# A graph layer on Trainium2: edge attributes in two matmuls with a block-diagonal weight, and sums of m in a VectorE accumulator

## The chip, the cores and the metric

The kernel runs on one core of one Trainium2 chip. The time is device microseconds of one execution of the program on that core; the median of three executions counts. The engines are named as in the profile: PE is TensorE's matmul, PEld its weight load, DVE is VectorE, ACT is ScalarE, POOL is GpSimd and SP is SyncE. POOL issues the gathers by index, SP the plain transfers.

## What is computed

One layer of a graph network on 12,500 nodes of 128 features and 212,500 edges of 64 attributes, sorted by destination.

```python
h = jnp.maximum(_layernorm(x, axis=-1), 0.0)
# with batch = 0, so that its column and the row W1[128] add nothing
m = jnp.concatenate([h[src], 0, edge_attr], axis=1) @ W1 + b1      # (212500, 256)
m = relu(_bn(m, g1, be1))            # mean and variance over all edges
agg = segment_sum(m, dst) / maximum(cnt, 1)[:, None]
h2 = relu(_bn(jnp.concatenate([h, 0, agg], axis=1) @ W2 + b2, g2, be2))
out = x + relu(h2 @ W3 + b3)
```

The first normalization needs the mean and the mean square of m over all edges before the relu can be applied, so the edges are gone through twice.

## The kernel before

**Start.** The nodes come in 25 blocks of 512. Layernorm, a turn by PE, and h @ W1[0:128] give a table P1 of 12,500 rows of 256 floats, which goes to HBM (`P1_d`; the profile calls it P_d). The weights of the edge attributes are loaded into `W1c`, the same 64 rows twice: into partitions 0 to 63 and 64 to 127. All columns of these weights are multiplied by `sgn`, the sign of g1.

**First pass.** The 212,500 edges are 415 groups of 512 edges and one of 20, in the order of the destinations; NG is 416. A group is four tiles of 128 edges, so its m is a tile of 128 partitions by 1024 floats. Each engine has its own program, written out group by group, and semaphores join them:

- POOL (line 468) gathers the rows of P1 for each of the four tiles into slot g mod 7 of `m_s` (seven slots in `area`). Before a slot is used again it waits for two things: that the slot's old m has been written to HBM (`s_mw`), and that PE's statistics have read it (`s_st`).
- PE computes the part of the edge attributes into PSUM (`ps_m`, two buffers, line 1003): four matmuls of 64 rows of contraction and 256 columns. Tiles 0 and 1 have their attributes in the upper 64 partitions of `ea`, tiles 2 and 3 in the lower 64, and the order 0, 2, 1, 3 makes two in a row use different halves of the array's rows. Then come four one-hot matmuls that count the edges of each node (line 1011), and the statistics of the group before (`stats`, lines 969 to 972): four matmuls with 32 columns of ones, two that sum m and two that sum q = m squared, each into its own 32 partitions of `ps_tot`, over all groups.
- DVE adds PSUM and the gathered rows to m (line 736, `s_m`), and then builds the one-hot masks for the next group (`one_hot`, lines 715 and 716, eight small instructions).
- ACT squares m into `q_s` (line 532, `s_q`), which has two buffers.
- SP writes m to HBM (`m_d`, line 367) and loads `ea` for four groups at a time (line 341).
- 100 jobs of the node stage (`early_part`) are spread over the groups.

**Between the passes** DVE copies `ps_tot` to `totals` (line 753), PE picks and spreads the sums (lines 1025, 1026), and DVE works out the threshold T. **Second pass:** SP loads m again, DVE clips it (line 781), ACT and DVE build selection masks, PE sums by destination (line 1036). The **node stage** follows.

Of the kernel before, what the change touches and what calls it, by code (L numbers as in the profile page):

```python
# [8 lines left out]
P = 128  # L9
EPS = 1e-5  # L10
WIN = 128
GT = 4
GE = GT * P
EA_GROUPS = 4
EA_SLOTS = 2
M_SLOTS = 7
# [10 lines left out]
def build(nc, x, src_main, src_tail, dst_main, dst_tail, dst, ea_main, ea_tail, W1, b1, g1, be1, W2, b2, g2, be2, W3, b3, out):  # L27
# [51 lines left out]
    with ExitStack() as ctx:  # L79
# [64 lines left out]
        W1a = sb("W1a", [P, L])  # L144
        W1c = sb("W1c", [2 * EF, L])
        ea_t = sb("ea_t", [EF, TAIL])
# [45 lines left out]

        s_const = sem("s_const")
        s_w1 = sem("s_w1")
        s_w = sem("s_w")
        s_wp = sem("s_wp")
# [111 lines left out]
        def _(sp):  # L308
            for c in range(NXL):
                for b in range(c * XL, min(NB, c * XL + XL)):  # L310
                    row_tiles_dma(sp, x, x_all[:, 4 * b:4 * b + 4, :], b, True, s_x[c])
                if c == 0:
                    for d, s in [(b1_bc[:, :], b1.partition_broadcast(P)), (W1b_bc[:, :], W1[NF, :].partition_broadcast(P)),
                                 (g1_bc[:, :], g1.partition_broadcast(P)), (W1a[:, :], W1[0:NF, :]),
                                 (W1c[0:EF, :], W1[NF + 1:, :]), (W1c[EF:, :], W1[NF + 1:, :])]:
                        sp.dma_start(d, s).then_inc(s_w1, 16)
# [61 lines left out]
            for s in range(M_SLOTS):  # L378
                sp.wait_ge(s_mw[s], 16 * len(range(s, NG, M_SLOTS)))
            sp.wait_ge(s_st, NG)  # L380
            sp.wait_ge(s_q, NG)
            sp.wait_ge(s_flag, 1)
# [53 lines left out]
        def _(pool):  # L436
            pool.memset(idx[:, TCOLS - 1:], 0).then_inc(s_ei0, 1)
            pool.memset(dst_hi_i[:, TCOLS - 1:], 0).then_inc(s_ei0, 1)
            pool.memset(grp_i, 0).then_inc(s_ei0, 1)
            pool.memset(ident[:, :], 0.0).then_inc(s_const, 1)  # L440
# [21 lines left out]
            for g in range(NG):  # L462
                s, r = g % M_SLOTS, rows(g)
                if g >= M_SLOTS:
                    pool.wait_ge(s_mw[s], 16 * (g // M_SLOTS))
                    pool.wait_ge(s_st, g - M_SLOTS + 1)
                for k in range(tiles(g)):
                    pool.indirect_dma_start(  # L468
                        out=m_s[s][0:r, k * L:(k + 1) * L], out_offset=None, in_=P1_d,
                        in_offset=bass.IndirectOffsetOnAxis(ap=idx[0:r, GT * g + k:GT * g + k + 1].bitcast(U32), axis=0),  # L470
                    ).then_inc(s_gat[s][k], 16)
# [114 lines left out]
        def _(dve):  # L586
# [21 lines left out]
            def ln_scale(c):  # L608
# [4 lines left out]
                                         ALU.mult, ALU.mult).then_inc(s_lnr, 1)  # L613

            dve.memset(ln_mv[:, :, :], 0.0)
            step(dve.memset(odd[:, :], 0.0))
# [8 lines left out]
            dve.tensor_tensor(W1a[:, :], W1a[:, :], sgn[:, :], ALU.mult)  # L625
            dve.tensor_tensor(W1c[:, :], W1c[:, :], sgn[:, :], ALU.mult).then_inc(s_sgn, 1)

# [95 lines left out]
            for g in range(NG):  # L723
# [13 lines left out]
                if g + 1 < NG:  # L737
                    one_hot(g + 1)
                if g in ranges:
                    ranges[g]()  # L740
# [10 lines left out]

            dve.wait_ge(s_st, NG)
            dve.tensor_copy(totals[:, :], ps_tot).then_inc(s_tot, 1)
# [181 lines left out]
        def _(pe):  # L935
# [27 lines left out]
            def stats(g):  # L963

                pe.wait_ge(s_q, g + 1)
                r, m, q = rows(g), m_s[g % M_SLOTS], q_s[g % 2]
                last = GF - 1
                if g < GF:
                    pe.matmul(ps_tot[0:32, :], ones[:, 0:32], m[:, 0:2 * L], start=(g == 0), stop=False, skip_group_check=True)  # L969
                    pe.matmul(ps_tot[32:64, :], ones[:, 0:32], m[:, 2 * L:], start=(g == 0), stop=(g == last), skip_group_check=True)  # L970
                    pe.matmul(ps_tot[64:96, :], ones[:, 0:32], q[:, 0:2 * L], start=(g == 0), stop=False, skip_group_check=True)  # L971
                    ins = pe.matmul(ps_tot[96:128, :], ones[:, 0:32], q[:, 2 * L:], start=(g == 0), stop=(g == last), skip_group_check=True)  # L972
                else:
                    pe.matmul(ps_tot[0:32, 0:L], ones[0:r, 0:32], m[0:r, 0:L], start=False, stop=True, skip_group_check=True)
                    ins = pe.matmul(ps_tot[64:96, 0:L], ones[0:r, 0:32], q[0:r, 0:L], start=False, stop=True, skip_group_check=True)
                ins.then_inc(s_st, 1)

# [15 lines left out]
            for g in range(NG):  # L993
# [3 lines left out]
                if g < GF:  # L997
                    if g % EA_GROUPS == 0:
                        pe.wait_ge(s_ea[u % EA_SLOTS], 16 * (u // EA_SLOTS + 1))
                    ea = ea_s[u % EA_SLOTS][:, (g % EA_GROUPS) * HALF:(g % EA_GROUPS + 1) * HALF]  # L1000
                    for k in (0, 2, 1, 3):
                        lo, a = EF * (k // 2), (k % 2) * P
                        ins = pe.matmul(ps_m[g % 2][:, k * L:(k + 1) * L], ea[lo:lo + EF, a:a + P], W1c[lo:lo + EF, :],  # L1003
                                        start=True, stop=True)
                else:
                    pe.wait_ge(s_eat, 16)
                    ins = pe.matmul(ps_m[g % 2][0:r, 0:L], ea_t[:, :], W1c[0:EF, :], start=True, stop=True)
                ins.then_inc(s_eam, 1)
# [10 lines left out]
                if g in job_of:  # L1019
                    early_part(job_of[g])  # L1020
            stats(NG - 1)
            pe.wait_ge(s_tot, 1)
            pe.wait_ge(s_pick, 5)
# [98 lines left out]
```

## Time and profile before

| | |
|---|---|
| median of 3 runs | 3318.92 us (3318.72 to 3327.04) |
| profiled execution, its own time | 3319.74 us |
| span of the profiled execution | 3317.9 us |
| first gather to last gather | 104.8 to 2185.8 us |
| busy in the span | PE 77%, DVE 62%, POOL 50%, PEld 48%, ACT 37% |
| mean granted PE clock | 0.873 of full speed |

The profile takes one execution; starts are us from the start of its span. A row of the timeline has start, duration, engine, line, operation, output<-input, and in brackets how long the engine sat idle before it and what ended that. "issue" is time in which the engine waited for nothing that the profile shows. Durations of PE overlap, since matmuls are pipelined. The clock of 0.5 means 1.2 GHz and 1.0 means 2.4 GHz.

### The profile page before, as it was taken

What the parts mean: (1) busy time and instruction counts of PE and PEld (TensorE: products, weight loads), DVE (VectorE), ACT (ScalarE), POOL (GpSimd) and SP (SyncE); (2) the same over time, 40 slices, a digit from 0 to 9 for tenths busy, and PEclk for the clock granted to TensorE, in tenths of its full rate; (3) what the DMA queues carried; (4) which work ended last, traced back from release to release, by engine and by line L of the source; (5) the groups of instructions that cost most, each with busy time, mean ns of one, the idle gap of its engine ahead of it and who ended that gap; (6) DMA issues with size and microseconds to landing.
All of it is one profiled execution on the core that took longest, in us unless ns stands there. A gap on an engine that the chain in (4) does not pass through costs nothing.

```text
span 3317.9 us, 49931 instructions
## 1 busy us (share of the span) xinstructions
PE 2539.1 (77%) x16882; PEld 1607.6 (48%) x16882; DVE 2070.7 (62%) x5736; ACT 1216.2 (37%) x2394; POOL 1663.3 (50%) x1740
## 2 busy tenths in 40 slices
PE   6666676676667777666766776669999999999998
PEld 4322232233223333222322332348899999898558
DVE  7565455555555555555554554568888888887777
ACT  5222222222222222222222222247777777775006
POOL 1577777777777777777777777720000000000322
PEclk9888878888887877888778777879999999999999
DMA  8677777777777777777777777758788888787644
GB/s 248 206 247 247 241 247 245 248 248 247 246 244 249 247 244 245 245 249 243 250 247 243 247 245 245 239 193 261 259 261 265 264 261 265 249 262 255 187 144 148
DMA packets 284130, 798.42 MB, mean 241 GB/s; under 512 B 46417, under 2 KB 86653, under 8 KB 283234
## 3 DMA queue, kind: packets, MB, share of 16 engines
q1 hardware_dynamic: 201874, 571.00, 50.8%
q0 software_dynamic: 82000, 224.22, 23.0%
q8 instruction: 135, 2.21, 0.3%
q14 instruction: 121, 0.99, 0.1%
HBM read 538.93 MB, written 256.10 MB: 240 GB/s over the span
## 4 chain that ended last, share of the span: by engine, by line
POOL 43%; PE 20%; DMA 15%; issue 14%; DVE 6%; SPq 1%; ACT 1%; POOLq 0%; DVEq 0%
POOL area L468 43%; DMA area<-m_d 12%; PE psum L1036 10%; PE psum L1072 4%; DVE area L781 3%; DMA area<-P_d,edges 3%; PE psum L1086 2%; PE psum L1068 1%; PE psum L969 1%; SPq L276 1%; DVE area L736 1%; PE psum L952 1%; ACT sums L505 0%; PE psum L1011 0%; DVE area L640 0%
## 5 line engine op out<-in xcount | busy, mean ns | idle before, releaser
L468 POOL DMA_INDIRECT area<-P_d,edges x1661 | 1576.0, 949 | 599.7 <-issue 501.1
L736 DVE TENSOR_TENSOR area<-psum,area 128x1024 f32<-128x1024 f32 x416 | 507.7, 1220 | 1001.2 <-DMA area<-P_d,edges 919.5
L532 ACT ACTIVATE area<-area 128x1024 f32<-128x1024 f32 x416 | 438.9, 1055 | 1577.8 <-DVE area L736 1560.2
L1036 PE MATMUL psum<-area 128*128 128x128 f32 x6644 | 793.6, 279 | 47.9 <-DVE area L781 45.1
L1036 PEld LDWEIGHTS psum<-area 128*128 128x128 f32 x6644 | 761.1, 192 | 80.6 <-DVE area L781 76.3
L1011 PE MATMUL psum<-hot_lo,hot_hi 128*98 128x128 bf16 x1661 | 212.5, 262 | 654.6 <-DVE hot_lo L716 653.7
L1003 PE MATMUL psum<-W1c,area 64*128 64x256 f32 x3320 | 589.3, 484 | 1.2 <-DVE area L640 1.2
L781 DVE TENSOR_TENSOR area<-area,T 128x1024 f32<-128x1024 f32 x416 | 508.0, 1221 | 122.2 <-DMA area<-m_d 118.2
L1003 PEld LDWEIGHTS psum<-W1c,area 64*128 64x128 f32 x3320 | 352.9, 230 | 462.3 <-issue 362.4
L969 PE MATMUL psum<-area,ones 128*32 128x512 f32 x830 | 561.6, 766 | 0.4 <-ACT area L532 0.4
L972 PE MATMUL psum<-area,ones 128*32 128x512 f32 x830 | 562.0, 766 | 0.0
L971 PE MATMUL psum<-area,ones 128*32 128x512 f32 x830 | 561.9, 766 | 0.0
L970 PE MATMUL psum<-area,ones 128*32 128x512 f32 x830 | 561.7, 766 | 0.0
L1011 PEld LDWEIGHTS psum<-hot_lo,hot_hi 128*98 128x98 bf16 x1661 | 141.5, 148 | 848.3 <-DVE hot_lo L716 805.2
L480 POOL TENSOR_TENSOR sums<-sums,edges 128x1024 f32<-128x1024 f32 (+1 forms) x25 | 57.6, 2303 | 970.8 <-DVE sums L857 970.8
L716 DVE TENSOR_SCALAR hot_lo<-iota_b,edges 128x128 bf16<-128x128 bf16 x1661 | 442.2, 277 | 0.0
L715 DVE TENSOR_SCALAR hot_hi<-iota_b,edges 128x98 bf16<-128x98 bf16 x1661 | 437.7, 272 | 0.0
L561 ACT ACTIVATE area<-iota,edges 128x128 f32<-128x128 f32 x1246 | 403.3, 386 | 0.2 <-issue 0.2
L568 ACT ACTIVATE area<-area,ones 128x384 f32<-128x384 f32 x416 | 255.8, 615 | 221.5 <-PE psum L1036 221.3
L790 DVE TENSOR_TENSOR sums<-sums,psum 128x256 f32 x416 | 172.8, 415 | 3.4 <-PE psum L1036 3.4
L1072 PE MATMUL psum<-sums,W2s 128*128 128x512 f32 (+1 forms) x300 | 133.6, 595 | 0.0
L797 DVE TENSOR_SCALAR area<-iota,edges 128x128 f32<-128x128 f32 x415 | 116.3, 280 | 0.7 <-DVE T L773 0.7
(148 smaller groups left out, 1435.7 us busy)
## 6 DMA issues: line engine op xcount, KB each, us to landing
m_d<-area SPq DMA_DIRECT2D x415, 512.0 KB
area<-m_d SPq DMA_DIRECT2D x415, 512.0 KB, 4.5
area<-in_ea_main SPq DMA_DIRECT2D x103, 512.0 KB, 5.4
area<-P_d,edges POOLq DMA_INDIRECT x1661, 3.4
early_d<-area SPq DMA_DIRECT2D x72, 256.0 KB
P_d<-area SPq DMA_DIRECT2D x24, 512.0 KB, 2.9
edges<-cnt_d SPq DMA_DIRECT2D x48, 256.0 KB, 4.2
edges<-early_d SPq DMA_DIRECT2D x24, 512.0 KB, 4.2
```

The costliest lines, as they stand in the source:

```text
L468: pool.indirect_dma_start(out=m_s[s][0:r, k * L:(k + 1) * L], out_offset=None, in_=P1_d, in_offset=bass.IndirectOffsetOnAxis(ap=idx[0:r, G ...
L532: act.activation(q_s[g % 2][0:r, 0:w], m_s[g % M_SLOTS][0:r, 0:w], ACT.Square).then_inc(s_q, 1)
L715: dve.tensor_scalar(hot_hi[0:r, g % 2, k, 0:NH], iota_b[0:r, 0:NH], dst_hi[0:r, j:j + 1], None, ALU.is_equal)
L716: ins = dve.tensor_scalar(hot_lo[0:r, g % 2, k, :], iota_b[0:r, :], dst_lo[0:r, j:j + 1], None, ALU.is_equal)
L736: dve.tensor_tensor(m_s[s][0:r, 0:w], ps_m[g % 2][0:r, 0:w], m_s[s][0:r, 0:w], ALU.add).then_inc(s_m, 1)
L781: return dve.tensor_tensor(v, v, T[0:r, :].unsqueeze(1).to_broadcast([r, nt, L]), ALU.max)
L969: pe.matmul(ps_tot[0:32, :], ones[:, 0:32], m[:, 0:2 * L], start=(g == 0), stop=False, skip_group_check=True)
L970: pe.matmul(ps_tot[32:64, :], ones[:, 0:32], m[:, 2 * L:], start=(g == 0), stop=(g == last), skip_group_check=True)
L971: pe.matmul(ps_tot[64:96, :], ones[:, 0:32], q[:, 0:2 * L], start=(g == 0), stop=False, skip_group_check=True)
L972: ins = pe.matmul(ps_tot[96:128, :], ones[:, 0:32], q[:, 2 * L:], start=(g == 0), stop=(g == last), skip_group_check=True)
L1003: ins = pe.matmul(ps_m[g % 2][:, k * L:(k + 1) * L], ea[lo:lo + EF, a:a + P], W1c[lo:lo + EF, :], start=True, stop=True)
L1036: ins = pe.matmul(bank_ap[:, h * width:(h + 1) * width], m_s[slot][0:r, k * L + h * P:k * L + (h + 1) * P], sel_k(k)[0:r, :], start=(k == ...
```

## The change

The edge attributes of a group are laid out so that partitions 0 to 63 hold those of tiles 0 and 2 and partitions 64 to 127 those of tiles 1 and 3. `W1c` becomes a block-diagonal matrix of 128 by 512 with zeros elsewhere: POOL clears it, SP's two loads of W1c wait for that. So two matmuls of 128 rows and 512 columns replace four of 64 rows and 256 columns.

m is no longer summed by PE group by group. DVE adds each group's m into `acc`, a tile of 128 by 1024 floats that it clears at the start, after the one-hot masks of the next group; PE sums `acc` once, behind the last group (`sums_of_m`). `stats` keeps the two matmuls of q. POOL waits, before it uses a slot again, for ACT's square (`s_q`) and for DVE's accumulation (`s_acc`) in place of PE's statistics.

```diff
-        W1c = sb("W1c", [2 * EF, L])
+        W1c = sb("W1c", [2 * EF, 2 * L])
+        acc = sb("acc", [P, GT * L])
...
-                                 (W1c[0:EF, :], W1[NF + 1:, :]), (W1c[EF:, :], W1[NF + 1:, :])]:
+                                 (W1c[0:EF, 0:L], W1[NF + 1:, :]), (W1c[EF:, L:], W1[NF + 1:, :])]:
+                        if d.shape[0] == EF:
+                            sp.wait_ge(s_w0, 1)
...
+            sp.wait_ge(s_acc, NG + 1)
...
+            pool.memset(W1c[:, :], 0.0).then_inc(s_w0, 1)
...
-                    pool.wait_ge(s_st, g - M_SLOTS + 1)
+                    pool.wait_ge(s_q, g - M_SLOTS + 1)
+                    pool.wait_ge(s_acc, g - M_SLOTS + 2)
...
+            dve.memset(acc[:, :], 0.0).then_inc(s_acc, 1)
...
-            dve.tensor_tensor(W1c[:, :], W1c[:, :], sgn[:, :], ALU.mult).then_inc(s_sgn, 1)
+            both = W1c[:, :].rearrange("p (h f) -> p h f", h=2)
+            dve.tensor_tensor(both, both, sgn[:, :].unsqueeze(1).to_broadcast([P, 2, L]), ALU.mult).then_inc(s_sgn, 1)
...
+                dve.wait_ge(s_m, g + 1)
+                dve.wait_ge(s_acc, g + 1)
+                dve.tensor_tensor(acc[0:r, 0:w], acc[0:r, 0:w], m_s[s][0:r, 0:w], ALU.add).then_inc(s_acc, 1)
...
-            dve.wait_ge(s_st, NG)
+            dve.wait_ge(s_st, NG + 1)
...
-                    pe.matmul(ps_tot[0:32, :], ones[:, 0:32], m[:, 0:2 * L], start=(g == 0), stop=False, skip_group_check=True)
-                    pe.matmul(ps_tot[32:64, :], ones[:, 0:32], m[:, 2 * L:], start=(g == 0), stop=(g == last), skip_group_check=True)
...
+            def sums_of_m():
+
+                pe.wait_ge(s_acc, NG + 1)
+                for h in range(2):
+                    ins = pe.matmul(ps_tot[32 * h:32 * h + 32, :], ones[:, 0:32], acc[:, 2 * h * L:2 * (h + 1) * L],
+                                    start=True, stop=True, skip_group_check=True)
                 ins.then_inc(s_st, 1)
...
-                    for k in (0, 2, 1, 3):
-                        lo, a = EF * (k // 2), (k % 2) * P
-                        ins = pe.matmul(ps_m[g % 2][:, k * L:(k + 1) * L], ea[lo:lo + EF, a:a + P], W1c[lo:lo + EF, :],
+                    for j in range(2):
+                        ins = pe.matmul(ps_m[g % 2][:, 2 * j * L:2 * (j + 1) * L], ea[:, j * P:(j + 1) * P], W1c[:, :],
                                         start=True, stop=True)
...
             stats(NG - 1)
+            sums_of_m()
```

On PE, one group in the middle of the first pass stands like this before (statistics of the group before at the end; line 1003 is the edge attributes, 1011 the counts):

```order
L1003 MATMUL psum<-W1c,area 128x256 [waits s_m]
L1003 MATMUL psum<-W1c,area 128x256 x3
L1011 MATMUL psum<-hot_lo,hot_hi 98x128 [waits s_hot]
L1011 MATMUL psum<-hot_lo,hot_hi 98x128 x3
L969 MATMUL psum<-area,ones 32x512 [waits s_q]
L970 MATMUL psum<-area,ones 32x512
L971 MATMUL psum<-area,ones 32x512
L972 MATMUL psum<-area,ones 32x512
```

And with the change (line 1020 is the edge attributes, 1028 the counts, 982 and 983 the statistics of q):

```order
L1020 MATMUL psum<-W1c,area 128x512 [waits s_m]
L1020 MATMUL psum<-W1c,area 128x512
L1028 MATMUL psum<-hot_lo,hot_hi 98x128 [waits s_hot]
L1028 MATMUL psum<-hot_lo,hot_hi 98x128 x3
L982 MATMUL psum<-area,ones 32x512 [waits s_q]
L983 MATMUL psum<-area,ones 32x512
```

Four matmuls of the attributes have become two of twice the width, and two of the four statistics are gone; the order is the same.

On DVE, around the place where one group's masks end and the next group's addition begins (early in the first pass), before:

```order
L716 TENSOR_SCALAR hot_lo<-iota_b,edges 128x128
L736 TENSOR_TENSOR area<-psum,area 128x1024 [waits s_gat2_3,s_gat2_2,s_eam,s_gat2_1,s_gat2_0]
L715 TENSOR_SCALAR hot_hi<-iota_b,edges 128x98 [waits s_cnt]
L716 TENSOR_SCALAR hot_lo<-iota_b,edges 128x128
L715 TENSOR_SCALAR hot_hi<-iota_b,edges 128x98
```

And with the change (line 726 is the last mask, 751 the accumulation, 746 the addition that gives m):

```order
L726 TENSOR_SCALAR hot_lo<-iota_b,edges 128x128
L751 TENSOR_TENSOR acc<-acc,area 128x1024 [waits s_acc,s_m]
L746 TENSOR_TENSOR area<-psum,area 128x1024 [waits s_gat4_3,s_gat4_2,s_eam,s_gat4_1,s_gat4_0]
L725 TENSOR_SCALAR hot_hi<-iota_b,edges 128x98 [waits s_cnt]
L726 TENSOR_SCALAR hot_lo<-iota_b,edges 128x128
```

A tensor-tensor instruction with both inputs in SBUF now stands between the last mask and the next addition, whose own inputs are one in PSUM and one in SBUF as before.

## Rows read from the trace of the kernel before

**Rows 1.** The page: busy time of the engines, then POOL and clock in 40 slices.
```profile
PE 2539.1 (77%) x16882; PEld 1607.6 (48%) x16882; DVE 2070.7 (62%) x5736; ACT 1216.2 (37%) x2394; POOL 1663.3 (50%) x1740
...
POOL 1577777777777777777777777720000000000322
PEclk9888878888887877888778777879999999999999
```
**Rows 2.** The page: the chain that ended last, by engine and by line.
```profile
POOL 43%; PE 20%; DMA 15%; issue 14%; DVE 6%; SPq 1%; ACT 1%; POOLq 0%; DVEq 0%
POOL area L468 43%; DMA area<-m_d 12%; PE psum L1036 10%; PE psum L1072 4%; DVE area L781 3%; DMA area<-P_d,edges 3%; PE psum L1086 2%; PE psum L1068 1%; PE psum L969 1%; SPq L276 1%; DVE area L736 1%; PE psum L952 1%; ACT sums L505 0%; PE psum L1011 0%; DVE area L640 0%
```
**Rows 3.** Groups by line, 600 to 1800 us: busy, mean ns | idle before.
```profile
L468 POOL DMA_INDIRECT area<-P_d,edges x958 | 908.0, 948 | 292.0 <-issue 289.5 <-PE psum L972 2.4
L1003 PE MATMUL psum<-W1c,area 64*128 64x256 f32 x1916 | 338.1, 481 | 0.0
...
L969 PE MATMUL psum<-area,ones 128*32 128x512 f32 x478 | 322.3, 764 | 0.0
L736 DVE TENSOR_TENSOR area<-psum,area 128x1024 f32<-128x1024 f32 x240 | 293.5, 1223 | 582.9 <-DMA area<-P_d,edges 535.5 <-PE psum L1003 46.8
```
**Rows 4.** Line 468 alone: shortest, median and longest gather; what its idle time waited for.
```profile
L468 POOL DMA_INDIRECT area<-P_d,edges x1661: 900/947/1626, 104.8 to 2185.8; - x185
...
  PE psum L972: 4.9, 16
```
**Rows 5.** Timeline, 163 to 165 us: two gathers and the tensor-tensor of line 704.
```profile
163.12 0.95 POOL L468 DMA_INDIRECT area<-P_d,edges  x1 [0.30 <-issue]
...
163.26 1.87 DVE L704 TENSOR_TENSOR edges<-sums,edges 128x1660 f32<-128x1660 f32 x1
...
164.37 1.58 POOL L468 DMA_INDIRECT area<-P_d,edges  x1 [0.30 <-issue]
```
**Rows 6.** Timeline, 120 to 122 us: a gather and the cast of line 658.
```profile
120.75 1.22 DVE L658 CAST sums<-sums 128x2048 f32<-128x2048 int32 x1
...
121.16 1.63 POOL L468 DMA_INDIRECT area<-P_d,edges  x1 [0.30 <-issue]
```
**Rows 7.** Timeline of DVE, 1013 to 1017 us: two groups in a row.
```profile
1013.93 1.23 DVE L736 TENSOR_TENSOR area<-psum,area 128x1024 f32<-128x1024 f32 x1 [6.15 <-DMA area<-P_d,edges]
...
1016.18 0.25 DVE L716 TENSOR_SCALAR hot_lo<-iota_b,edges 128x128 bf16<-128x128 bf16 x1
1016.34 1.22 DVE L736 TENSOR_TENSOR area<-psum,area 128x1024 f32<-128x1024 f32 x1
```
**Rows 8.** Timeline of POOL, 1017 us: the gather beside the second of these.
```profile
1017.23 0.94 POOL L468 DMA_INDIRECT area<-P_d,edges  x1 [0.30 <-issue]
```
**Rows 9.** Timeline, 131 us: the last mask of another group and a gather.
```profile
131.57 0.25 DVE L716 TENSOR_SCALAR hot_lo<-iota_b,edges 128x128 bf16<-128x128 bf16 x1
...
131.84 0.95 POOL L468 DMA_INDIRECT area<-P_d,edges  x1 [0.31 <-issue]
```
**Rows 10.** The page, group of line 781: a tensor-tensor with both inputs in SBUF.
```profile
L781 DVE TENSOR_TENSOR area<-area,T 128x1024 f32<-128x1024 f32 x416 | 508.0, 1221 | 122.2 <-DMA area<-m_d 118.2
```
**Rows 11.** PE's groups by form, node stage: fp32, 128 rows, 512 columns, two instructions each.
```profile
L1072 PE MATMUL psum<-sums,W2s 128*128 128x512 f32 x288 | 131.2, 605 | 0.0
```
**Rows 12.** Busy time by stretch: PE, PEld, DVE, ACT, POOL; granted clock; DMA share, GB/s.
```profile
900.00:1500.00 600.00, 414.35 (x2496) 179.51 (x2488) 308.87 (x1087) 141.91 (x149) 454.02 (x480) 0.81 0.75 246
...
2400.00:3000.00 600.00, 567.66 (x4753) 544.08 (x4753) 513.12 (x893) 443.03 (x1189) 0.00 (x0) 1.00 0.82 261
```
**Rows 13.** The chain between the passes: start us, us, what.
```profile
2190.98 1.06 PE psum L969
2192.06 0.83 PE psum L969
...
2193.95 0.70 DVE totals L753
```
**Rows 14.** Timeline of DVE at the start: it waits for the load of W1c.
```profile
9.51 0.53 DVE L620 TENSOR_SCALAR sums<-g_bc 128x256 f32<-128x256 f32 x1 [2.53 <-DMA W1c<-in_W]
```

More of the change, by code:

```diff
@@ L193, in build @@
         s_const = sem("s_const")
+        s_w0 = sem("s_w0")
         s_w1 = sem("s_w1")
+        s_acc = sem("s_acc")
         s_w = sem("s_w")
@@ L965, in stats @@
                 pe.wait_ge(s_q, g + 1)
-                r, m, q = rows(g), m_s[g % M_SLOTS], q_s[g % 2]
+                r, q = rows(g), q_s[g % 2]
                 last = GF - 1
                 if g < GF:
-                    pe.matmul(ps_tot[0:32, :], ones[:, 0:32], m[:, 0:2 * L], start=(g == 0), stop=False, skip_group_check=True)
-                    pe.matmul(ps_tot[32:64, :], ones[:, 0:32], m[:, 2 * L:], start=(g == 0), stop=(g == last), skip_group_check=True)
                     pe.matmul(ps_tot[64:96, :], ones[:, 0:32], q[:, 0:2 * L], start=(g == 0), stop=False, skip_group_check=True)
@@ L973, in stats @@
                 else:
-                    pe.matmul(ps_tot[0:32, 0:L], ones[0:r, 0:32], m[0:r, 0:L], start=False, stop=True, skip_group_check=True)
                     ins = pe.matmul(ps_tot[64:96, 0:L], ones[0:r, 0:32], q[0:r, 0:L], start=False, stop=True, skip_group_check=True)
+                ins.then_inc(s_st, 1)
+            def sums_of_m():
[3 more added lines that the diff above has]
+                                    start=True, stop=True, skip_group_check=True)
                 ins.then_inc(s_st, 1)
@@ L1006, in _ @@
                     pe.wait_ge(s_eat, 16)
-                    ins = pe.matmul(ps_m[g % 2][0:r, 0:L], ea_t[:, :], W1c[0:EF, :], start=True, stop=True)
+                    ins = pe.matmul(ps_m[g % 2][0:r, 0:L], ea_t[:, :], W1c[0:EF, 0:L], start=True, stop=True)
                 ins.then_inc(s_eam, 1)
@@ L1105 @@
     f = ea.shape[1]
-    ea_main = ea[:full].reshape(full // GE, 2, HALF, f).transpose(1, 3, 0, 2).reshape(2 * f, full // 2)
+    ea_main = ea[:full].reshape(full // GE, 2, 2, P, f).transpose(2, 4, 0, 1, 3).reshape(2 * f, full // 2)
     ea_tail = ea[full:].T
```

## The prediction, made blind

> **What bounds the kernel now.** I read the page first. PE is the busiest engine over the whole span, but the slices of POOL and of the clock split the run in two: until slice 27 POOL stands at an even 7 tenths, the clock at 0.7 to 0.8, and after it POOL is idle and the clock near 1.0 [rows 1]. Both edits lie in the first part, so PE's total says nothing about them. The chain that ended last does: 43% of the span is POOL's line 468, the gathers, and most of "issue" is the pause between two of them [rows 2].
>
> Then the groups of a quiet stretch, 600 to 1800 us. POOL made 958 gathers, busy 908.0 us and idle 292.0 us, of which 289.5 is "issue": together 1.2526 us a gather, and it waited for others for 2.4 us [rows 3]. Four of them make 5.01 us a group, and 416 groups of this are the whole first pass (1660 x 1.2526 = 2079 us, against 2081 us from the first gather to the last one in [rows 4]). Everybody else waits for this beat. DVE's addition, line 736, has 582.9 us of idle time ahead of it, 535.5 of that for the gathers' data [rows 3]. PE is busy 414 of 600 us [rows 12]. So the first pass lasts as long as POOL takes to issue 1661 gathers. **What PE gives up here shortens nothing, and the one question that has a price is what the change does to the beat of the gathers.**
>
> **Edge attributes.** Before, four matmuls of 64 rows cost 338.1 / 240 = 1.41 us a group at a mean clock of 0.8 [rows 3]. The new shape, 128 rows and 512 columns, stands in the node stage: 288 instructions are 144 matmuls in 131.2 us, 0.91 us each at almost full clock [rows 11], so two are 1.82 us, and some 2.25 us at a clock of 0.81. The edit makes PE's work longer, by about 0.84 us a group: the four small ones ran in pairs on the two halves of the array.
>
> **Sums of m off PE.** The four statistics of a group, lines 969 to 972, have a row each, alike within 0.2 us: 322.3 us busy in a stretch of 1200 us [rows 3]. Together that is 1289, more than the stretch: they run side by side. Two of four then save no time. PE goes from 3.46 us a group (414.35 / 600 x 5.01) to about 4.3, still under 5.01. This is hidden under the gathers. If that cover were gone it would cost 416 x 0.84 = 350 us. Who waits for PE is the addition of DVE, 46.8 us in 240 groups now [rows 3]; that may grow, but the slots take it up: the ring of seven holds six groups, 30 us, ahead of POOL.
>
> **Slots.** POOL's wait for the statistics (4.9 us in 16 waits over the whole run [rows 4]) becomes one for ACT's square and DVE's accumulation, seven groups behind. The accumulation comes some 2.4 us after the start of the addition, the statistics it replaces about as late. So this wait costs between -5 us and 0; I take 0. Queued behind it are the four gathers of the group, nothing else.
>
> **The accumulation on DVE.** It has 128 x 1024 floats, both inputs in SBUF; the nearest row is line 781, 1221 ns [rows 10]. Two groups in a row take 2.41 us from addition to addition now (1013.93 to 1016.34 [rows 7]), so 3.6 us with the accumulation, and 1.4 us of the 5.01 stay free. As DVE time it is hidden. Queued behind it is the next addition, later by up to 1.2 us in places where two groups come close together; the ring hides that as well.
>
> **What it does to POOL.** In the first pass DVE has never, but once, run a large tensor-tensor with both inputs in SBUF. The addition of line 736 has one in PSUM, and the gathers beside it keep their 0.95 us. The one is line 704, at 163.26 us for 1.87 us. The gather that began inside it, at 164.37, took 1.58 us instead of 0.95; the one that began 0.14 us before it kept 0.95 [rows 5]. It ended at 165.95, which is 0.82 us after line 704. The same picture stands at the cast of line 658, where the gather of 121.16 took 1.63 us and ended at 122.79, 0.82 us after the cast [rows 6]. These are the two longest of 1661 gathers, whose median is 0.947 and longest 1.626 [rows 4], and a third, of 1.27 us, is the only other one over 1.05. I read it so: about 0.95 - 0.82 = 0.13 us after its start a gather needs something that such a DVE instruction holds until its end, and only there. The delay is then: end of the DVE instruction, less the gather's start, less 0.13, if that point falls inside.
>
> **The sum.** Where will the accumulation lie? Right behind the last mask, which in close sequence means 0.16 us after that one's start (1016.18 to 1016.34 [rows 7]). Laid over the trace at two places: masks at 131.57, so accumulation from 131.73 to 132.95; the gather of 131.84 [rows 9] has its point at 131.97 and loses 0.98 us. Masks at 1016.18, so 1016.34 to 1017.56; the gather of 1017.23 [rows 8] has its point at 1017.36 and loses 0.20 us. These are near the two ends. The addition starts when data land, and that varies by more than one beat, so I take the phase as even: a window of 1.22 us meets one of the points, 1.25 us apart, with 0.98 of a chance, and the mean loss when met is half of it, 0.61. That is 0.60 us a group, 415 x 0.60 = 248 us. The two ends are 0 (always in the gap) and 1.09 us a group, 452 us (the accumulation starts just ahead of the point, at the earliest at the gather's start).
>
> **The ends of the pass.** At the start POOL clears W1c and DVE clears acc, the latter no more than 1.22 us (the price of the addition of the same size) in a stretch where DVE sits idle for 2.53 us before line 620 [rows 14]; multiplying 512 columns in place of 256 by the signs adds less than the 0.53 us of the first of these steps [rows 14]. I take 0.3 us. Behind the last group two matmuls on acc follow the statistics: these take 1.06 + 0.83 = 1.9 us for all four side by side at the clock granted there, up to the copy at 2193.95 [rows 13], and two side by side the same. Nothing covers them: 1.9 us. Together 2.2 us.
>
> Sum: 3319.7 (the profiled execution's own time) + 248 + 2 = 3570. The runs' median is 0.8 us lower, so 3569 us. The second pass and the node stage are untouched.
>
> **Rivals.** *No contention* (the inference above, as a mechanism of this kernel: line 704 delayed its gather for another reason, say its broadcast input, or a plain tensor-tensor holds nothing a gather needs). For it: one gather beside one such instruction is one observation. Against it: the equal 0.82 us in both cases. Then the beat stays at 1.2526 and the time is 3319 + 2 = 3321 us, no change. Chance 0.13.
> *Phase locking:* the same mechanism with another size. A delay moves the next gathers, their landing and the next accumulation. If the landing time were steady, the window would sit at one phase; between 0.2 and 0.9 us a group this gives 83 to 374 us, 3402 to 3695. It is part of my forecast's range.
> *PE becomes the bound:* 4.3 us a group holds at a clock of 0.81; at 0.5 it would be 4.3 x 0.81 / 0.5 = 7.0 us. From 5.6 us a group on PE decides; were the whole pass at 0.5, it would last 416 x 7.0 = 2912 us, or some 4150 us in all. Against it: the clock goes up where PE is busier, 1.00 at 568 of 600 us busy, 0.81 at 414 [rows 12]. Chance of anything above my range: 0.05.
> *Faster:* only if slot waits were the limit now. They are 4.9 us in the run [rows 4], and the 1.9 us at the end take a part back, so 3315 at best. Chance 0.02.
>
> **How the numbers follow.** Forecast with its sizes, contention once a group: 0.80, of which I expect nearly all between 3390 and 3690. No contention 0.13, PE or another bound 0.05, faster 0.02. The range of 3390 to 3690 leaves out about 2 in 10: the three rivals, whose sum is 0.20. Within 0.3% (10 us, about what a measurement of this kernel tells from none) lies the case without contention and part of the faster one: same 0.13, faster 0.02, slower 0.85.
>
> **What would show it.** Gathers: mean duration of line 468 up from 0.949 to about 1.10 us, with a quarter of them between 0.95 and 2.1 and the rest unchanged, each long one ending 0.82 us after an accumulation; the pause of 0.30 unchanged. POOL's "waits for DVE or ACT" near nothing. The last gather near 2435 in place of 2186. PE busy about 4.3 us a group at a clock not lower than now. If the gathers keep 0.95 us and the pass its length, my reading of line 704 is wrong; if the pass is longer with gathers of 0.95, it is the slots, PE or DVE.

## The result, and the profile after

The changed kernel takes 3570.33 us in the median of 8 runs (3560.5 to 3583.79), the kernel before 3319.15 (3317.86 to 3327.04). The ratio is 1.0753 with a 95% interval of 1.0731 to 1.0774: 251 us slower, where 250 were forecast. The agreement is partly luck, as the section on the steps shows.

The page of the changed kernel, busy time of its engines, answers to [rows 1]. A group row has busy us, mean ns of one | idle time before it and what ended most of it.

```profile
PE 2807.2 (79%) x13564; PEld 1579.0 (44%) x13564; DVE 2527.3 (71%) x6153; ACT 1215.4 (34%) x2394; POOL 1913.7 (54%) x1741
...
L476 POOL DMA_INDIRECT area<-P_d,edges x1661 | 1825.9, 1099 | 600.0 <-issue 483.0
...
L1020 PE MATMUL psum<-W1c,area 128*128 128x512 f32 x1660 | 956.0, 705 | 1.2 <-DVE area L650 1.2
...
L751 DVE TENSOR_TENSOR acc<-acc,area 128x1024 f32<-128x1024 f32 x416 | 504.5, 1213 | 0.0
```

POOL's idle time ahead of the gathers is what it was, 600.0 us against 599.7 before. Its busy time in them went from 1576.0 to 1825.9: 249.9 us more for the same 1661 gathers, 1099 ns each in place of 949. The two profiled executions differ by 253.9 us (3573.64 against 3319.74), so this is all but 4 us of it. Line 476 alone, answering to [rows 4] (shortest, median, longest; then its waits):

```profile
L476 POOL DMA_INDIRECT area<-P_d,edges x1661: 942/947/2574, 105.5 to 2435.4; - x185
...
  issue: 483.0, 1585
...
  ACT area L540: 22.9, 75
```

The median has not moved from 947 ns. So it is not that gathering became slower: a part of the gathers became much longer. 383 of the 1661 take more than 1.0 us, and the time of all gathers beyond 947 ns adds up to 254 us. Of those 383, 373 end within 15 ns of 0.82 us after the end of an accumulation, 371 of them within 10 ns, as the two gathers of [rows 5, 6] did. They account for 248 us. Seven others take at most 1.05 us. One is the last gather, that of 20 rows, which ends 0.77 us after an accumulation, and the other two stand beside the instructions that [rows 5, 6] show, now lines 714 and 668. A sample from the timeline (start, duration):

```profile
408.99 2.04 POOL L476 DMA_INDIRECT area<-P_d,edges  x1 [0.30 <-ACT area L540]
409.00 1.21 DVE L751 TENSOR_TENSOR acc<-acc,area 128x1024 f32<-128x1024 f32 x1
411.33 0.94 POOL L476 DMA_INDIRECT area<-P_d,edges  x1 [0.30 <-issue]
```

The accumulation ends at 410.21, the gather beside it at 411.03, and the next one comes after the usual 0.30 us, 2.34 us after the last and not 1.25. The longest gather, of 2.57 us, meets two instructions in a row:

```profile
120.38 1.23 DVE L751 TENSOR_TENSOR acc<-acc,area 128x1024 f32<-128x1024 f32 x1
...
120.99 2.57 POOL L476 DMA_INDIRECT area<-P_d,edges  x1 [0.30 <-issue]
121.52 1.23 DVE L668 CAST sums<-sums 128x2048 f32<-128x2048 int32 x1
```

It begins inside the accumulation, the cast starts 0.09 us before that has ended, and the gather ends at 123.56, 0.82 us after the cast. Such a pair held it through both.

### The profile page after: what moved, and what is told of

Read it like the earlier page. It is cut to its first block, busy times and chain, and to the rows that moved or that the text cites. A ratio compares the mean times of both kernels' runs of the same rounds, so it can differ in the third digit from the quotient of the medians.

```text
span 3571.8 us, 44129 instructions
## 1 busy us (share of the span) xinstructions
PE 2807.2 (79%) x13564; PEld 1579.0 (44%) x13564; DVE 2527.3 (71%) x6153; ACT 1215.4 (34%) x2394; POOL 1913.7 (54%) x1741
## 3 DMA queue, kind: packets, MB, share of 16 engines
q14 instruction: 127, 1.04, 0.1%
## 4 chain that ended last, share of the span: by engine, by line
POOL 35%; DMA 22%; PE 17%; issue 12%; DVE 10%; ACT 3%; SPq 1%; POOLq 0%; DVEq 0%
POOL area L476 35%; DMA area<-m_d 12%; DMA area<-P_d,edges 10%; PE psum L1054 9%; PE psum L1090 4%; DVE area L794 3%; DVE area L746 3%; ACT area L540 2%; PE psum L1104 2%; PE psum L1086 1%; DVE hot_hi L725 1%; DVE hot_lo L726 1%; DVE acc L751 1%; SPq L279 1%; PE psum L1020 1%
## 5 line engine op out<-in xcount | busy, mean ns | idle before, releaser
L476 POOL DMA_INDIRECT area<-P_d,edges x1661 | 1825.9, 1099 | 600.0 <-issue 483.0
L1020 PE MATMUL psum<-W1c,area 128*128 128x512 f32 x1660 | 956.0, 705 | 1.2 <-DVE area L650 1.2
L1028 PE MATMUL psum<-hot_lo,hot_hi 128*98 128x128 bf16 x1661 | 190.7, 243 | 633.1 <-DVE hot_lo L726 632.6
L1020 PEld LDWEIGHTS psum<-W1c,area 128*128 128x128 f32 x1660 | 338.7, 223 | 625.9 <-issue 558.3
L982 PE MATMUL psum<-area,ones 128*32 128x512 f32 x830 | 518.6, 712 | 0.5 <-ACT area L540 0.5
L983 PE MATMUL psum<-area,ones 128*32 128x512 f32 x830 | 518.8, 712 | 0.0
L751 DVE TENSOR_TENSOR acc<-acc,area 128x1024 f32<-128x1024 f32 x416 | 504.5, 1213 | 0.0
L1090 PE MATMUL psum<-sums,W2s 128*128 128x512 f32 (+1 forms) x300 | 134.9, 600 | 0.0
L1002 PE MATMUL psum<-sums,W2s 128*128 128x512 f32 (+1 forms) x150 | 99.8, 752 | 0.0
```

Source lines behind the costliest of these rows:

```text
L476: pool.indirect_dma_start(out=m_s[s][0:r, k * L:(k + 1) * L], out_offset=None, in_=P1_d, in_offset=bass.IndirectOffsetOnAxis(ap=idx[0:r, G ...
L751: dve.tensor_tensor(acc[0:r, 0:w], acc[0:r, 0:w], m_s[s][0:r, 0:w], ALU.add).then_inc(s_acc, 1)
L1020: ins = pe.matmul(ps_m[g % 2][:, 2 * j * L:2 * (j + 1) * L], ea[:, j * P:(j + 1) * P], W1c[:, :], start=True, stop=True)
```

## The experiments

Three theories were put against each other. A: a VectorE instruction with both inputs in SBUF holds something that a gather needs shortly after its start. B: PE got more to do with each group, and that makes the pass longer. C: VectorE, or the seven slots, are loaded up by an instruction of that length, whatever it reads. In the short diffs, "the accumulation" is line 751 of the changed kernel.

### One part of the change at a time

**attr_only** takes the accumulator out and gives the sums of m back to PE; POOL's waits for the slots are again those of the kernel before:

```diff
-                dve.tensor_tensor(acc[0:r, 0:w], acc[0:r, 0:w], m_s[s][0:r, 0:w], ALU.add).then_inc(s_acc, 1)
...
+                    pe.matmul(ps_tot[0:32, :], ones[:, 0:32], m[:, 0:2 * L], start=(g == 0), stop=False, skip_group_check=True)
+                    pe.matmul(ps_tot[32:64, :], ones[:, 0:32], m[:, 2 * L:], start=(g == 0), stop=(g == last), skip_group_check=True)
```

> The edge attributes by two block-diagonal matmuls alone; the sums of m stay on PE as before. Theory A (a VectorE tensor-tensor with both inputs in SBUF holds what a gather needs about 0.13 us after its start): no such instruction is added, so the gathers keep 0.947 us and the time is that of before, 3319 us, within 5 us; PE's busy time in the first pass goes from 3.46 to about 4.3 us a group. Theory B (the pass got longer because PE has more to do with each group): most of the 250 us stays, 3500 us or more.

Measured: 3321.84 us, ratio 0.9993 (0.9980 to 1.0006), no difference.

**acc_only** has the accumulator and the four old matmuls of 64 rows, with the old layouts of W1c and of the attributes:

```diff
-                    for j in range(2):
-                        ins = pe.matmul(ps_m[g % 2][:, 2 * j * L:2 * (j + 1) * L], ea[:, j * P:(j + 1) * P], W1c[:, :],
+                    for k in (0, 2, 1, 3):
+                        lo, a = EF * (k // 2), (k % 2) * P
+                        ins = pe.matmul(ps_m[g % 2][:, k * L:(k + 1) * L], ea[lo:lo + EF, a:a + P], W1c[lo:lo + EF, :],
```

> The accumulator on VectorE alone, with the edge attributes by four matmuls as before. Theory A: the whole loss, 3570 us (3545 to 3595), with about 380 gathers over 1.0 us, each ending 0.82 us after an accumulation. Theory B: near 3320 us, since PE has no more to do than before.

Measured: 3572.63 us, ratio 1.0750 (1.0714 to 1.0787): the whole loss, with 384 gathers over 1.0 us. The gathers' rows on the pages of attr_only and acc_only:

```profile
L474 POOL DMA_INDIRECT area<-P_d,edges x1661 | 1579.3, 951 | 599.9 <-issue 501.6
```
```profile
L473 POOL DMA_INDIRECT area<-P_d,edges x1661 | 1833.7, 1104 | 600.1 <-issue 482.9
```

Theory B is out. In attr_only PE has both the new matmuls and all four statistics of a group, and nothing comes of it. Its busy time by stretch, answering to [rows 12] (PE, PEld, DVE, ACT, POOL; clock; DMA share, GB/s), attr_only and then the changed kernel:

```profile
900.00:1500.00 600.00, 466.35 (x2012) 170.82 (x2016) 305.12 (x1082) 141.88 (x150) 454.01 (x479) 0.89 0.74 246
```
```profile
900.00:1500.00 600.00, 446.69 (x1384) 156.81 (x1386) 394.06 (x1087) 127.91 (x135) 469.56 (x429) 0.86 0.67 220
```

PE's 466 us of 600 stand against 414 before, and the granted clock is higher, 0.89 against 0.81. POOL issues 479 gathers in the stretch, as before 480; in the changed kernel only 429.

### The same length, one SBUF input less

**psum_in** puts an instruction of the same length and place there, that reads PSUM instead of acc. It adds nothing up, so the sums of m are wrong. Where a run uses this free bank (psum[:, 6]), VectorE also waits once, ahead of the first masks, until the start of the program has done with it:

```diff
-                dve.tensor_tensor(acc[0:r, 0:w], acc[0:r, 0:w], m_s[s][0:r, 0:w], ALU.add).then_inc(s_acc, 1)
+                zero = psum[0:r, 6, 0:L].unsqueeze(1).to_broadcast([r, tiles(g), L])
+                dve.tensor_tensor(acc[0:r, 0:w].rearrange("p (k f) -> p k f", f=L), zero,
+                                  m_s[s][0:r, 0:w].rearrange("p (k f) -> p k f", f=L), ALU.add).then_inc(s_acc, 1)
```

> The changed kernel, but the accumulation reads one input from a PSUM bank (256 columns, repeated four times) in place of acc, and writes acc as before; so acc doesn't sum and the statistics of m are wrong. Same place, same length (about 1.2 us), same bytes written to SBUF, one SBUF input less. Theory A: gathers of 0.947 us throughout, 3321 us. Theory C (what delays a gather is any long VectorE instruction that writes SBUF at that moment, or the mere load of VectorE and of the slots): 3570 us.

Measured: 3323.24 us, ratio 1.0004 (0.9989 to 1.0020). Page rows, and a gather in the middle of such an instruction:

```profile
L476 POOL DMA_INDIRECT area<-P_d,edges x1661 | 1573.8, 948 | 599.1 <-issue 478.0
...
L753 DVE TENSOR_TENSOR acc<-psum,area 128x1024 f32<-128x1024 f32 x416 | 504.1, 1212 | 0.0
...
511.94 1.21 DVE L753 TENSOR_TENSOR acc<-psum,area 128x1024 f32<-128x1024 f32 x1
512.25 0.95 POOL L476 DMA_INDIRECT area<-P_d,edges  x1 [0.30 <-issue]
```

416 instructions of 1212 ns instead of 1213, VectorE as busy, the same bytes written to SBUF, and the gathers are back at 948 ns. That excludes theory C: one input moved from SBUF to PSUM is worth 250 us.

**psum_acc** uses this for the change's own purpose. The accumulator lies in a free PSUM bank, both halves of m go into the same 512 columns, and PE sums its copy with weights of 0.5 at the end, once for each half of the totals, so that these are right:

```diff
-                dve.tensor_tensor(acc[0:r, 0:w], acc[0:r, 0:w], m_s[s][0:r, 0:w], ALU.add).then_inc(s_acc, 1)
...
+                    for h in range(2):
+                        dve.wait_ge(s_acc, 2 * g + h + 1)
+                        dve.tensor_tensor(ps_acc, m_s[s][:, 2 * h * L:2 * (h + 1) * L], ps_acc, ALU.add).then_inc(s_acc, 1)
...
+                    ins = pe.matmul(ps_tot[32 * h:32 * h + 32, :], half[:, 0:32], acc[:, :],
```

> The changed kernel with the accumulator in a free PSUM bank: both halves of m are added, one after the other, into the same 512 columns, with one input in SBUF and one in PSUM; behind the last group it is copied out and summed with weights of 0.5, so that the totals are right. VectorE does the same work in two instructions of about 0.7 us. Theory A: no gather is delayed, 3321 us (3317 to 3326), the same as before the change. Theory C (VectorE's load or its length): above 3450 us.

Measured: 3327.9 us, ratio 1.0009 (0.9998 to 1.0019). The median lies 2 us above the expected span. The kernel before, run beside it, took 3325.58, and by the ratio there is no loss. VectorE is busier than in the changed kernel, 460 us of 600 against 394, and the gathers take 951 ns:

```profile
L479 POOL DMA_INDIRECT area<-P_d,edges x1661 | 1579.9, 951 | 599.6 <-issue 480.4
...
900.00:1500.00 600.00, 467.62 (x1544) 167.22 (x1543) 459.62 (x1327) 142.56 (x150) 454.08 (x479) 0.90 0.75 246
```

So the accumulator is mended, but it wins nothing either. PE's time is hidden under the gathers, and it isn't even spared any: in this row 467.62 us for 479 gathers are 3.90 us a group, and 3.89 in attr_only's, which has two statistics more. No version tried beats the kernel before.

### How the loss goes with the length

**half** accumulates 512 of the 1024 columns and leaves the sums over tiles 2 and 3 out:

```diff
-                dve.tensor_tensor(acc[0:r, 0:w], acc[0:r, 0:w], m_s[s][0:r, 0:w], ALU.add).then_inc(s_acc, 1)
+                dve.tensor_tensor(acc[0:r, 0:w // 2], acc[0:r, 0:w // 2], m_s[s][0:r, 0:w // 2], ALU.add).then_inc(s_acc, 1)
```

> The changed kernel with the accumulation cut to the first 512 of 1024 columns; the sums of m over tiles 2 and 3 are left out. The instruction takes about 0.69 us (from 0.42 us for 256 columns and 1.22 for 1024). Theory A with an even phase: the loss goes with the square of the length, 0.69 x 0.69 / (2 x 1.25) = 0.19 us a group, 79 us, so 3400 us (3380 to 3425), and no gather longer than 0.95 + 0.69 = 1.64 us. A loss in proportion to the work (DVE time, bytes) would be 0.56 of 250, 3460 us.

Measured: 3395.79 us, ratio 1.0218 (1.0195 to 1.0241), a loss of 72 us, and 218 gathers over 1.0 us. Half the columns (681 ns, 0.56 of the length) cost 29% of the whole, near the square of the length (32%) and far from the length itself. The trace has both factors: 208 gathers ended 0.82 us after an accumulation, against 373, and each lost 0.37 us in the mean, against 0.66. These are two lengths, and a place in the group that matters too, as the next section shows. The longest gather, 2.4 us at 119.97, is again one that begins in an accumulation and ends 0.82 us after the cast behind it. Gathers of 2.3 to 2.5 us stand in attr_only and psum_acc too, and there they end 0.82 us after the tensor-tensor of [rows 5].

**split2** makes two halves of it, back to back:

```diff
+                h = w // 2
+                dve.tensor_tensor(acc[0:r, 0:h], acc[0:r, 0:h], m_s[s][0:r, 0:h], ALU.add)
+                dve.tensor_tensor(acc[0:r, h:w], acc[0:r, h:w], m_s[s][0:r, h:w], ALU.add).then_inc(s_acc, 1)
```

> The changed kernel with the accumulation in two instructions of 512 columns, one right behind the other: the same sums and the same VectorE time or a little more. Theory A, if what is held is given up between the two: a gather waits at most for the end of the piece that it meets, 0.34 us on average, with a chance near 1 in the 1.25 us between points: 0.34 us a group, 140 us, so 3460 us (3430 to 3490), and hardly a gather over 1.64 us. If it is held through both, or the loss goes with the work: 3570 us as the unsplit one, with gathers of up to 2.1 us.

Measured: 3599.09 us, ratio 1.0822 (1.0801 to 1.0844), so the second case, a loss of 274 us against 251. The timeline shows it (the two halves are lines 752 and 753):

```profile
411.76 0.68 DVE L752 TENSOR_TENSOR acc<-acc,area 128x512 f32<-128x512 f32 x1
411.76 2.11 POOL L476 DMA_INDIRECT area<-P_d,edges  x1 [0.30 <-ACT area L540]
412.36 0.68 DVE L753 TENSOR_TENSOR acc<-acc,area 128x512 f32<-128x512 f32 x1
```

The second half starts 0.08 us before the first has ended, and the gather ends at 413.87, 0.83 us after the end of the second. Some 190 gathers met the first half and ended about 1.42 us after its end, which is 0.82 after the end of the second. Two such instructions that overlap hold as one.

**split_gap** puts a small copy from PSUM between the halves:

```diff
+                dve.tensor_tensor(acc[0:r, 0:h], acc[0:r, 0:h], m_s[s][0:r, 0:h], ALU.add)
+                dve.tensor_copy(spare[:, :], psum[:, 6, 0:P])
+                dve.tensor_tensor(acc[0:r, h:w], acc[0:r, h:w], m_s[s][0:r, h:w], ALU.add).then_inc(s_acc, 1)
```

> The accumulation in two instructions of 512 columns with the same small copy from PSUM between them. If a gather was held through both halves in the split kernel because they stood back to back with no release between, the gap frees it: each half costs what the half-width accumulation cost, or less for the second: 3320 + 72 + 50 to 72 = 3440 to 3470 us, and no gather above 1.65 us but the odd ones. If the hold doesn't end in a gap of this size: 3600 us.

Measured: 3432.05 us, ratio 1.0340 (1.0306 to 1.0373), a loss of 112 us, a little under the expected 120 to 150. A gather that meets the first half ends behind it, beside the second:

```profile
726.19 0.69 DVE L754 TENSOR_TENSOR acc<-acc,area 128x512 f32<-128x512 f32 x1
726.45 1.25 POOL L477 DMA_INDIRECT area<-P_d,edges  x1 [0.30 <-issue]
726.79 0.28 DVE L755 COPY spare<-psum 128x128 f32<-128x128 f32 x1
726.99 0.68 DVE L756 TENSOR_TENSOR acc<-acc,area 128x512 f32<-128x512 f32 x1
```

It ends at 727.70, 0.82 us after line 754's end at 726.88. With more instructions and more VectorE time, the loss is 112 us in place of split2's 274. Whether the copy itself or the 0.11 us without an accumulation lets the gather in isn't shown.

### How it goes with the place

**early** has the accumulation ahead of the masks of the next group:

```diff
+                dve.wait_ge(s_m, g + 1)
+                dve.wait_ge(s_acc, g + 1)
+                dve.tensor_tensor(acc[0:r, 0:w], acc[0:r, 0:w], m_s[s][0:r, 0:w], ALU.add).then_inc(s_acc, 1)
                 if g + 1 < NG:
                     one_hot(g + 1)
```

> The changed kernel with the accumulation right behind the addition that gives m, ahead of the masks of the next group, so some 1.3 us earlier. Even phase (the landing of the data scatters by more than the 1.25 us between gathers): the same loss, 3570 us (3540 to 3600). If the place in the group set the loss: another one by up to 170 us either way.

Measured: 3483.84 us, ratio 1.0476 (1.0455 to 1.0497), a loss of 158 us and not 250. The expectation failed: the place matters. One reason is that the phase is not even. In the changed kernel 90 of 416 accumulations begin within 10 ns of the start of a gather, as at 409.00 above, where an even phase would give 415 x 20 / 1250 = 7. Each costs that gather the full 2.04 - 0.95 = 1.09 us. In early the crowd stands just ahead of the accumulation:

```profile
409.14 0.95 POOL L476 DMA_INDIRECT area<-P_d,edges  x1 [0.30 <-issue]
409.18 1.23 DVE L749 TENSOR_TENSOR acc<-acc,area 128x1024 f32<-128x1024 f32 x1
```

93 gathers that start within 50 ns of the accumulation, 66 of them ahead of it, keep their 0.95 us. I read the crowd so, without a run for it alone: a group's addition starts when its last gather has landed, and that pulls the two engines into step.

The other reason is that being just ahead doesn't always help. In the changed kernel 79 gathers, most of that crowd among them, begin up to 0.08 us ahead of an accumulation, and every one is held, for 1.04 to 1.15 us, 86 us together. One of them, with the mask and the accumulation beside it:

```profile
967.63 0.24 DVE L726 TENSOR_SCALAR hot_lo<-iota_b,edges 128x128 bf16<-128x128 bf16 x1
967.73 2.09 POOL L476 DMA_INDIRECT area<-P_d,edges  x1 [0.30 <-issue]
967.79 1.22 DVE L751 TENSOR_TENSOR acc<-acc,area 128x1024 f32<-128x1024 f32 x1
```

Those that begin 0.15 us or more ahead go free, but for one. What differs is the instruction ahead. Behind a mask (the changed kernel, acc_only, half, split2, out_psum, copy and the first half in split_gap) all 72 gathers that begin 0.03 to 0.10 us ahead are held. Behind an instruction that reads PSUM (early, shift, the second half in split_gap) none of 114 is. Why isn't shown. The masks do touch something that gathers use: in the kernel before, those that begin 0.50 to 0.55 us after a gather's start take 0.44 us in the mean, and those within 0.45 us of it 0.25.

**shift** tests this with one more instruction, the copy from PSUM, between the last mask and the accumulation at its old place:

```diff
+                dve.tensor_copy(spare[:, :], psum[:, 6, 0:P])
                 dve.tensor_tensor(acc[0:r, 0:w], acc[0:r, 0:w], m_s[s][0:r, 0:w], ALU.add).then_inc(s_acc, 1)
```

> The changed kernel with one small VectorE instruction (a copy of 128 x 128 from PSUM into a spare tile, about 0.2 us to the next start) between the last mask and the accumulation, so more work in all. In the changed kernel 90 of 416 accumulations begin within 10 ns of the start of a gather and each of these gathers loses the full 1.1 us; in the kernel with the accumulation moved ahead of the masks as many gathers start just ahead of it and lose nothing. Theory A with an uneven phase: 0.2 us later these gathers begin ahead of the accumulation and go free, so about 90 us are won: 3480 us (3450 to 3520). Theory A with an even phase: no change by the shift, 3570 us. Any theory of load: 3570 us or a little more.

Measured: 3475.7 us, ratio 1.0471 (1.0391 to 1.0552), a loss of 155 us. More work, and 95 us less than the changed kernel. Now 112 gathers start about 0.2 us ahead of an accumulation and none of them is delayed; none starts within 10 ns of one. The run moves the crowd and puts another instruction ahead at the same time, so it can't say how much of the 95 us belongs to which. A met gather is delayed as ever (it ends at 1008.54, 0.81 us after 1007.73):

```profile
1005.94 0.96 POOL L477 DMA_INDIRECT area<-P_d,edges  x1 [0.30 <-issue]
...
1006.51 1.22 DVE L754 TENSOR_TENSOR acc<-acc,area 128x1024 f32<-128x1024 f32 x1
1007.20 1.34 POOL L477 DMA_INDIRECT area<-P_d,edges  x1 [0.30 <-issue]
```

### What is held

**out_psum** is half with its output in PSUM, so both inputs in SBUF and nothing written there; the sums of m are left out:

```diff
-                dve.tensor_tensor(acc[0:r, 0:w], acc[0:r, 0:w], m_s[s][0:r, 0:w], ALU.add).then_inc(s_acc, 1)
+                dve.tensor_tensor(psum[0:r, 6, 0:w // 2], acc[0:r, 0:w // 2], m_s[s][0:r, 0:w // 2], ALU.add).then_inc(s_acc, 1)
```

> The half-width accumulation with its output in a PSUM bank: both inputs in SBUF, 512 columns, nothing written to SBUF; the sums of m are left out. If the reads are what a gather waits for: the same as the half-width kernel, 3396 us (3380 to 3410). If the write to SBUF is: 3321 us.

Measured: 3413.69 us, ratio 1.0284 (1.0240 to 1.0329), a loss of 93 us where half has 72. It is 4 us over the expected range, and as big as that of an instruction that writes SBUF, at least. With psum_in, where the write to SBUF stayed and one read left, this says: of a tensor-tensor, it is the second read that a gather waits for. It is 20 us dearer than half. Its instruction takes 718 ns against 681, some 8 us by the square of the length, and it met more gathers, 260 against 208; why more isn't shown.

**copy** has a plain copy in place of the accumulation, and nothing is summed:

```diff
-                dve.tensor_tensor(acc[0:r, 0:w], acc[0:r, 0:w], m_s[s][0:r, 0:w], ALU.add).then_inc(s_acc, 1)
+                dve.tensor_copy(acc[0:r, 0:w], m_s[s][0:r, 0:w]).then_inc(s_acc, 1)
```

> The changed kernel with a plain fp32 copy of m to acc (128 x 1024, SBUF to SBUF) in place of the accumulation; nothing is summed. One SBUF input only. The cast of the kernel before delayed a gather in the same way, so: about 0.6 us long, and a loss like that of the half-width accumulation, 60 to 80 us, 3390 us (3370 to 3410), delayed gathers ending 0.82 us after the copy. If only two SBUF inputs count: 3321 us.

Measured: 3435.69 us, ratio 1.0351 (1.0321 to 1.0381), a loss of 115 us. One SBUF input is not enough for safety, but the size was missed: 60 to 80 us were expected. The rows show two ways of meeting:

```profile
530.88 0.69 DVE L751 COPY acc<-area 128x1024 f32<-128x1024 f32 x1
530.99 1.40 POOL L476 DMA_INDIRECT area<-P_d,edges  x1 [0.30 <-ACT area L540]
```
```profile
495.38 1.10 POOL L476 DMA_INDIRECT area<-P_d,edges  x1 [0.30 <-issue]
...
495.68 0.68 DVE L751 COPY acc<-area 128x1024 f32<-128x1024 f32 x1
```

The first gather starts inside the copy and ends 0.82 us after it, the old way. The second began 0.30 us ahead of the copy and still takes 1.10 us, ending 0.12 us after the copy's end. No accumulation with two inputs does that: of 273 gathers of the changed kernel that start 0.15 to 0.95 us ahead of one, all but one take at most 1.02 us. So this copy holds something that a gather needs later too. Of its 395 gathers over 1.0 us, 282 are of the first way and cost 91 us, and 105 are of the second, which costs 28 us together with 14 shorter ones. The copy does 1024 columns in 0.68 us, the time of the tensor-tensor for 512. It also waits itself: 75 of the 416 copies take 0.81 to 0.88 us, and all of these begin 0.60 to 0.75 us after the start of a gather; the last mask ahead of them is held up too, 0.45 us or so in place of 0.24.

The Trainium skill, "SBUF — State Buffer", section "Who interferes with whom", has this division: two SBUF inputs take the read interface of a pair of ports that VectorE shares with GpSimd, a 2-port mode of a copy the pair itself. With that the traces agree, in that both delay gathers and a tensor-tensor with one input in PSUM doesn't. The same section infers that a tensor-tensor doesn't stall the making of descriptors. If that is taken to mean that a gather by index goes free beside one, these traces speak against it: 373 gathers ended 0.82 us after an accumulation, and the mean went to 1099 ns. Whether the wait is for the reading of the indices or for something else isn't shown.

## The prediction, step by step

- **The bound.** Right. The first pass is as long as POOL's 1661 gathers; the loss is 249.9 us of gather time, and attr_only with 13% more PE time in a stretch (466 against 414 us) costs nothing.
- **PE.** Right. Forecast 4.3 us a group; the changed kernel has 446.69 us for 429 gathers, 4.17 a group at a clock of 0.86. At the old beat it is less, 3.9 in psum_acc and attr_only: I had reckoned at the old clock of 0.81, and the granted clock there was 0.90 and 0.89. That the sums off PE save nothing is right too (3.90 against 3.89). The rival in which PE becomes the bound was never near.
- **Slots.** Right: idle time ahead of the gathers 600.0 us against 599.7. Some pauses of 0.30 us bear the name of ACT now, 22.9 us in 75, but the pauses are no longer.
- **VectorE time is hidden.** Right, and psum_acc shows it with more of it.
- **The mechanism.** Right: one gather beside line 704 and one beside the cast were read for what they are, and 373 more have the same 0.82 us. The cast has one SBUF input, so "two SBUF inputs" was too narrow a name, as copy shows; the accumulation falls under it all the same.
- **The size of one meeting.** Right for the changed kernel. The point of 0.13 us after the gather's start makes the window 1.22 us wide, from 0.13 us ahead of the accumulation. Its 79 gathers up to 0.08 us ahead are held, and those 0.15 us ahead go free but for one. It isn't a general size: behind an instruction that reads PSUM the window begins somewhere between 0.03 us ahead and 0.05 us behind the start.
- **The even phase.** Wrong, and luck that it didn't matter. The chance of a meeting was 373 of 415, 0.90 and not 0.98, and the mean loss when met 0.66 us and not 0.61, because of the crowd at full price. The product is 0.60 us a group, as forecast. The place of the accumulation is luck too: early and shift lose 158 and 155 us. For early, the edge that lies 0.04 us behind the start leaves a window of about 1.06 us; with an even phase that would be 415 x 1.06 x 1.06 / (2 x 1.25) = 187 us, an estimate, so of the 93 us less, some 60 would be the edge and 30 the phase. What carried the forecast was the mechanism and the range from phase locking (3402 to 3695); that it hit 250 to the microsecond is chance.
- **The ends of the pass.** Forecast 2.2 us. From the issue of the last full gather to the copy of the totals it was 9.35 us before (2184.60 to 2193.95) and 9.67 after:

```profile
2434.12 3.76 DMA area<-P_d,edges
...
2439.63 1.13 DVE acc L751
2440.76 0.35 DVE area L746
2441.13 0.42 ACT area L540
2441.56 0.04 issue
2441.60 0.61 PE psum L985 x2
2442.22 1.55 PE psum L992 x4
2443.77 0.02 issue
2443.79 0.70 DVE totals L766
```

  That is 0.3 us and not 1.9. The sums over acc (line 992, 1.55 us) are there as forecast, but the statistics ahead of them on this chain have shrunk to 0.61 us from 1.06 + 0.83 + 0.56 + 0.42, since the last full group's are done while VectorE accumulates. The start cost 0.7 us, where 0.3 were taken: first gather at 105.5 against 104.8. The rest of the span behind the first pass is some 3 us longer in this execution (the clips run from 2459.0 to 3301.3, before from 2209.2 to 3048.1), which nothing in the change explains and which is small beside the scatter of the changed kernel's runs (3560.5 to 3583.79).

## What to carry to other kernels

Before work is moved to an idle-looking VectorE, ask where its operands lie. If POOL's gathers set the pace, a tensor-tensor with both inputs in SBUF is paid for by POOL, here 0.6 us for each 1.2 us instruction, though no wait for a semaphore between the two accounts for it; with one input in PSUM it was free here. The median of a row won't show it: compare the mean and the longest with the median, and look at what lies beside the long ones. And one odd row of a trace can be worth more than all the regular ones, since it is the only place where the new neighbours have already met.

## What the runs showed of the hardware

- A gather by index that begins inside a tensor-tensor with two SBUF inputs ends 0.82 us after that instruction (373 gathers of the changed kernel, within 15 ns); alone it takes 0.947 us.
- Behind a mask (bf16, SBUF to SBUF), a gather that begins 0.03 to 0.10 us ahead of such an instruction is held too, 72 of 72. Behind an instruction that reads PSUM it is not, 0 of 114.
- Two such instructions whose execution overlaps by 0.08 us hold like one. With a small instruction on PSUM between them, and 0.11 us free of both, the gather got in, and the loss went from 274 to 112 us.
- The output doesn't matter for this (in PSUM 93 us, in SBUF 72 us, for 512 columns). An SBUF-to-SBUF copy of 0.68 us delays gathers in two ways and costs 115 us, and is itself delayed by 0.13 to 0.2 us when it begins 0.60 to 0.75 us after a gather's start.
- The gathers and the accumulations weren't spread evenly against each other: 90 of 416 began within 10 ns, where an even phase would give 7. Moving the accumulation by 0.2 us, with an instruction on PSUM ahead of it, changed the loss by 95 us.
- Granted clock from 900 to 1500 us, beside PE's busy time in these 600 us: 0.75 at 396 (acc_only), 0.81 at 414 (before), 0.86 at 447 (changed), 0.89 at 466 (attr_only), 0.90 at 468 (psum_acc). Early had 0.90 at 442, so the busy time alone doesn't order them.
